# Layer-1 cross-attention scores from full-precision keys in two row halves of TensorE, two chunks to one exponential

**Profiler page.** How to read it: one execution, slowest core, us unless ns; L and a number is a source line. 1 busy time by engine, 2 the same in 40 slices (tenths; PEclk the granted TensorE clock), 3 DMA queues, 4 the chain that set the end, 5 groups by cost and what they waited for, 6 DMA issues and landing times.

```text
span 212.9 us, 3822 instructions; the slowest of 8 cores (210.0 to 212.9 us)
## 1 busy us (share of the span) xinstructions
PE 196.2 (92%) x1488; PEld 158.6 (74%) x1488; DVE 117.0 (55%) x216; ACT 133.1 (63%) x254; POOL 75.0 (35%) x83
## 2 busy tenths in 40 slices
PE   0298979899999999999999999999989999999995
PEld 0295968678788888878887894798857766777694
DVE  4027866977866565743233347645877476670031
ACT  6226546578688776677994793866556556456522
POOL 7501037994423314241452463348960000000010
PEclk9999999999999999999999999999999999999999
DMA  5899890000000000000000000000000000000000
GB/s 89 285 302 330 150 312 30 3 3 2 0 3 0 0 0 0 3 0 0 0 5 0 0 0 3 0 0 3 2 0 3 0 3 0 3 0 5 0 0 15
DMA packets 3458, 8.27 MB, mean 39 GB/s; under 512 B 784, under 2 KB 1408, under 8 KB 3440
## 3 DMA queue, kind: packets, MB, share of 16 engines
q1 hardware_dynamic: 3152, 7.94, 12.9%
q10 hardware_dynamic: 288, 0.08, 0.2%
HBM read 7.96 MB, written 0.07 MB: 38 GB/s over the span
## 4 chain that ended last, share of the span: by engine, by line
PE 80%; DVE 11%; DMA 4%; ACT 2%; issue 1%; POOL 0%; ACTq 0%; DVEq 0%; POOLq 0%
PE ps L613 8%; PE ps L517 7%; PE ps L670 5%; PE ps L606 5%; PE ps L603 4%; PE ps L651 4%; PE ps L653 4%; PE ps L604 4%; PE ps L652 4%; DMA cols<-in_cols 4%; DVE pmax L544 3%; PE ps L345 3%; DVE pmax L537 3%; PE ps L1093 2%; PE ps L1092 2%; PE ps L289 2%
## 5 line engine op out<-in xcount | busy, mean ns | idle before, releaser
L623 ACT ACTIVATE pT<-ps 125x448 f32<-125x448 f32 x80 | 42.8, 544 | 25.5 <-PE ps L613 23.7
L544 DVE TENSOR_REDUCE pmax<-ps 112x1 f32<-112x500 f32 (+1 forms) x66 | 43.1, 677 | 20.5 <-PE ps L517 20.5
L631 POOL TENSOR_TENSOR p_lo<-pT,p_hi 125x448 fp32r<-125x448 f32 x20 | 23.8, 1192 | 41.1 <-ACT p_hi L627 41.1
L627 ACT CAST p_hi<-pT 125x448 fp32r<-125x448 f32 x48 | 27.3, 568 | 1.4
L517 PE MATMUL ps<-c_hi,q_hi 99*112 99x500 f32 (+1 forms) x66 | 26.2, 402 | 1.0
L316 POOL TENSOR_TENSOR rstd<-var,neg_half 128x1 f32<-128x1 f32 x6 | 3.3, 558 | 66.1 <-DVE var L298 66.0
L631 DVE TENSOR_TENSOR p_lo<-pT,p_hi 125x448 fp32r<-125x448 f32 x28 | 18.2, 651 | 12.3 <-ACT p_hi L627 12.0
L606 PE MATMUL ps<-qk_hi,k_hl 128*125 128x448 f32 x48 | 19.0, 399 | 0.0
L603 PE MATMUL ps<-q_lo,c_hi 96*125 96x448 f32 x48 | 18.2, 380 | 0.0
L613 PE MATMUL ps<-q_lo,c_hi 99*125 99x448 f32 x48 | 17.9, 372 | 0.4 <-ACT q_lo L592 0.3
L651 PE MATMUL ps<-p_hi,cv_hi 125*97 125x448 f32 x48 | 17.7, 369 | 0.0
(11 more groups left out here) (188 smaller groups left out, 396.0 us busy)
## 6 DMA issues: line engine op xcount, KB each, us to landing
ctxa<-in_ctx SPq DMA_DIRECT2D x2, 594.0 KB, 11.8
full<-in_full SPq DMA_DIRECT2D x1, 622.0 KB, 13.3
sa_wq<-in_sa_wq SPq DMA_DIRECT2D x1, 512.0 KB, 7.3
sa_wk<-in_sa_wk SPq DMA_DIRECT2D x1, 512.0 KB, 8.1
sa_wv<-in_sa_wv SPq DMA_DIRECT2D x1, 512.0 KB, 9.4
sa_wo<-in_sa_wo SPq DMA_DIRECT2D x1, 512.0 KB, 10.5
ca_wq<-in_ca_wq SPq DMA_DIRECT2D x1, 512.0 KB, 14.2
ca_wo<-in_ca_wo SPq DMA_DIRECT2D x1, 512.0 KB, 18.4
```

What stands on the lines that cost most here:

```text
L544: dve.tensor_reduce(pmax[0:w, u % B, t, i % NB:i % NB + 1], ps[0:w, g % 2, 0:BLK], AX.X, ALU.max).then_inc(sem(n + ".free"), 1)
L623: act.activation(pT[g % (DEPTH, PAIR_DEPTH)[layer]][:, :], ps[0:KP, 2 + g % 3, 0:HS], ACT.Exp, scale=scale).then_inc(sem(n + ".p"), 1)
L627: act.copy(p_hi[g % DEPTH][:, :], pT[g % DEPTH][:, :]).then_inc(sem("ca0.ph"), 1)
L631: eng.tensor_tensor(p_lo[g % DEPTH][:, :], pT[g % DEPTH][:, :], p_hi[g % DEPTH][:, :].bitcast(F32), ALU.subtract).then_inc(sem("ca0" + sig ...
```

**Timings so far.**

| what | value |
|---|---|
| time, median of 3 runs (range) | 213.81 us (213.55 to 214.29) |
| profiled execution, its own time | 214.7 us |
| its span on the slowest core | 212.9 us |
| granted TensorE clock, cores 0 to 7 | 0.999 to 1.000 of full speed |
| busy share: TensorE, weight loads | 92%, 74% |
| busy share: VectorE, ScalarE, GpSimd | 55%, 63%, 35% |
| chain that ended last, by engine | TensorE 80%, VectorE 11%, DMA 4%, ScalarE 2% |
| one exponential of 448 columns | 544 ns, 96 of them in both layers |

**Computes.**

```python
h = _layernorm(x, ln2_w, ln2_b)
q = (h @ q_w + q_b).reshape(B, T, H, HD).transpose(0, 2, 1, 3)
k = (enc @ k_w + k_b).reshape(B, S, H, HD).transpose(0, 2, 1, 3)
v = (enc @ v_w + v_b).reshape(B, S, H, HD).transpose(0, 2, 1, 3)
attn = jnp.einsum('bhtd,bhsd->bhts', q, k) * scale
attn = jnp.where(enc_mask[:, None, None, :], neg, attn)
attn = jax.nn.softmax(attn, axis=-1)
ca = jnp.einsum('bhts,bhsd->bhtd', attn, v).transpose(0, 2, 1, 3).reshape(B, T, C)
x = x + ca @ out_w + out_b
```

**Modification.** The queries of a unit are laid out in 128 rows: two halves of 64 rows, each with four heads of 8 dimensions, a row for the shift by the maximum and a row for the key mask. The keys have the same rows (the weights write a one for the shift row and the mask penalty for the mask row). Scores of a chunk are two f32 products, one in each half of TensorE's rows, 64 rows by 224 query columns, each to a bank of its own; two chunks are side by side in two banks, and one exponential takes both. The maxima are fp32r products of the same halves with rounded copies of keys and queries, two pieces at a time. The shift is added by VectorE to the whole query tile. The products that took the queries back to context space go, as do the split of the keys and one of their two copies. Within a step of two chunks, the value products of the step two before are issued first, then the scores, then two pieces of maxima. The diff, cut:

```diff
-        q_m = q_bd[:, :].rearrange("p (u h s) -> p u h s", u=UNITS, h=PAIRS)
-        q_hi = sb("q_hi", [CA, UNITS, PAIRS, S], F32R)
-        q_lo = sb("q_lo", [CA, UNITS, PAIRS, S], F32R)
+        q_rows = q_bd[:, :].rearrange("p (t u h s) -> p t u h s", t=2, u=UNITS, h=TILE_HEADS)
+        q_base, q_full = q_rows[:, 0], q_rows[:, 1]
+        q_r = sb("q_r", [128, UNITS, TILE_HEADS, S], F32R)
+        n4 = sb("n4", [128, 2, 128])
         pmax, nmax = sb("pmax", [128, B, BATCH_TILES, NB + 1]), sb("nmax", [128, B, BATCH_TILES])
...
         vals = sb("vals", [KP, B, NC, PAIRS, TILE_COLS])
-        qk_hi = sb("qk_hi", [128, UNITS, PAIRS, S], F32R)
-        qk_lo = sb("qk_lo", [128, UNITS, PAIRS, S], F32R)
+        k_r = sb("k_r", [128, UNITS, T], F32R)
 
         col, at = {}, 0
...
+        def exp_pair_act(act, p):
+
+            act.wait_ge(*upto("ca1.s", p + 1))
+            if p >= PAIR_DEPTH:
+                act.wait_ge(*upto("ca1.pv", p - PAIR_DEPTH + 1))
+            act.activation(pT_pair[p % PAIR_DEPTH].rearrange("p (j x) -> p j x", j=2),
+                           ps[0:KP, SCORE_BANKS[p % 2]:SCORE_BANKS[p % 2] + 2, 0:HS], ACT.Exp, scale=scale1
+                           ).then_inc(sem("ca1.p"), 1)
 
...
-        def value_pair_pe(pe, g):
-
-            u, c = g // NC, g % NC
+        def value_pair_pe(pe, n):
+
+            u, c = 2 * n // NC, 2 * n % NC + 1
             e, b = u // B, u % B
-            pe.wait_ge(*upto("ca1.p", g + 1))
+            pe.wait_ge(*upto("ca1.p", n + 1))
...
             if c == 1 and u >= 2:
                 pe.wait_ge(*upto("ca1.o", u - 1))
             for k in (c - 1, c):
-                p = pT[(g - c + k) % PAIR_DEPTH]
                 for t in range(GROUPS):
+                    at = (t // 2 * 2 + (k + 1 - c)) * 2 * QT + t % 2 * QT
                     mm = pe.matmul(ps[TILE_COLS * t:TILE_COLS * (t + 1), 6 + u % 2, 0:QT],
-                                   vals[:, b, k, GROUPS * e + t, :], p[:, t * QT:(t + 1) * QT],
+                                   vals[:, b, k, GROUPS * e + t, :], pT_pair[n % PAIR_DEPTH][:, at:at + QT],
                                    start=(k == 0), stop=(k == NC - 1))
...
+        def cross1_pe(pe):
+
+            for p in range(NC * UNITS // 2):
+                u, c = 2 * p // NC, 2 * p % NC
+                if p >= 2:
+                    value_pair_pe(pe, p - 2)
+                scores1_pair_pe(pe, p)
+                if u + 1 < UNITS and c == LAST_PAIR:
+                    shift1_pe(pe, u + 1)
+                maxima1_pair_pe(pe, p + 1)
+                if 2 * p == PICKS_AT:
+                    pick_pe(pe, 0, None)
+                if 2 * p == LAST_PICKS_AT:
+                    pick_pe(pe, 1, 0)
+            value_pair_pe(pe, NC * UNITS // 2 - 2)
+            value_pair_pe(pe, NC * UNITS // 2 - 1)
+            keep_clock_pe(pe, 3, 4)
+            pick_pe(pe, 1, 1)
+            project_cross1_pe(pe)
 
...
+        def cross1_act(act):
+            for p in range(NC * UNITS // 2):
+                u, c = 2 * p // NC, 2 * p % NC
+                exp_pair_act(act, p)
+                if u > 0 and c == PAIR_OUT_AT:
+                    output_act(act, 1, u - 1)
+            output_act(act, 1, UNITS - 1)
+
...
+        def cross1_dve(dve):
+            maxima1_pair_dve(dve, 0)
+            for p in range(NC * UNITS // 2):
+                u, c = 2 * p // NC, 2 * p % NC
+                if u + 1 < UNITS and c == LAST_PAIR:
+                    negated1_dve(dve, u + 1)
+                    shift1_dve(dve, u + 1)
+                maxima1_pair_dve(dve, p + 1)
+                if 2 * p == PICKS_AT:
                     picked_dve(dve, 0)
-            if layer == 0:
-                low(dve, NC * UNITS - 1, ".pl")
-                for j in (2, 3):
-                    heads0_cross_dve(dve, j)
-            else:
-                picked_dve(dve, 1)
-                headsT1_dve(dve)
+            picked_dve(dve, 1)
+            headsT1_dve(dve)
...
         def first_query1_dve(dve):
 
             dve.wait_ge(*upto("ca1.q", 1))
-            dve.scalar_tensor_tensor(qk_hi[:, 0, :, :], ps[:, 7, 0:S].unsqueeze(1).broadcast_to([128, PAIRS, S]),
-                                     col["q_b_twice"][:, 0:1],
-                                     hmask2[:, :].unsqueeze(2).broadcast_to([128, PAIRS, S]), ALU.add, ALU.mult
-                                     ).then_inc(sem("ca1.qk"), 1)
+            dve.scalar_tensor_tensor(q_r[:, 0, :, :], spread(ps[:, 7, of_tokens(0)]), col["q_b_rows"][:, 0:1],
+                                     head_rows(), ALU.add, ALU.mult).then_inc(sem("ca1.qr"), 1)
 
...
-        def masked_query1_pool(pool, u):
+                               bias=col["q_b_rows"][:, e:e + 1]).then_inc(sem("ca1.qs"), 1)
+
+        def query_rows_pool(pool, u):
             e, b = u // B, u % B
             pool.wait_ge(*upto("ca1.qs", e + 1))
-            pool.tensor_tensor(q_m[:, place(u), :, :],
-                               qT[:, 1 + e, b * SLOT:b * SLOT + S].unsqueeze(1).broadcast_to([128, PAIRS, S]),
-                               hmask2[:, :].unsqueeze(2).broadcast_to([128, PAIRS, S]),
-                               ALU.mult).then_inc(sem("ca1.qm"), 1)
-
-        def high_query1_act(act, u):
-            act.wait_ge(*upto("ca1.qm", u + 1))
-            act.copy(unit(qk_hi, u, 128), unit(q_m, u, 128)).then_inc(sem("ca1.qk"), 1)
-
-        def low_query1_pool(pool, u):
-            pool.wait_ge(*upto("ca1.qk", u + 1))
-            pool.wait_ge(*upto("ca1.qm", u + 1))
-            pool.tensor_tensor(unit(qk_lo, u, 128), unit(q_m, u, 128), unit(qk_hi, u, 128).bitcast(F32), ALU.subtract
-                               ).then_inc(sem("ca1.ql"), 1)
-
-        def query_bank(u, lo):
-            return (2, 5 - u)[lo] if u < B else 5
-
-        def context_queries1_pe(pe, u, lo):
-
-            if lo:
-                pe.wait_ge(*upto("ca1.ql", u + 1))
+            pool.tensor_tensor(q_base[:, u, :, :], spread(qT[:, 1 + e, of_tokens(b)]), head_rows(), ALU.mult
+                               ).then_inc(sem("ca1.qb"), 1)
+
+        def rounded_query1_act(act, u):
+            act.wait_ge(*upto("ca1.qb", u + 1))
+            act.copy(q_r[:, u, :, :], q_base[:, u, :, :]).then_inc(sem("ca1.qr"), 1)
+
...
+        def row_tile(t, j, u):
+
+            return t[half(j), u, :, :].rearrange("p h s -> p (h s)")
+
+        def piece1(i):
+
+            j, pair, k = i % 2, i // 2 // NB, i // 2 % NB
+            return j, pair, k, 2 * j + pair
+
+        def maximum1_pe(pe, u, i, bank):
+
+            j, pair, k, t = piece1(i)
+            pe.matmul(ps[0:QT, bank, 0:BLK], row_tile(q_r, j, u)[:, pair * QT:(pair + 1) * QT],
+                      k_r[half(j), u, k * BLK:(k + 1) * BLK], start=True, stop=True).then_inc(sem("ca1.piece"), 1)
+
+        def pair1(slot):
+
+            for i in (2 * slot, 2 * slot + 1):
+                yield 1 + i // MAXIMA, i % MAXIMA
+
+        def maxima1_pair_pe(pe, slot):
+
+            if slot >= (UNITS - 1) * MAXIMA // 2:
+                return
+            for u, i in pair1(slot):
+                g = pieces(1, u) + i
+                if i == 0:
+                    pe.wait_ge(*upto("ca1.qr", u + 1))
+                    pe.wait_ge(*upto("keys.r", NB * (u + 1)))
+                pe.wait_ge(*upto("ca1.free", g - 1))
+                maximum1_pe(pe, u, i, g % 2)
+
+        def maxima1_pair_dve(dve, slot):
+            if slot >= (UNITS - 1) * MAXIMA // 2:
+                return
+            for u, i in pair1(slot):
+                j, pair, k, t = piece1(i)
+                g = pieces(1, u) + i
+                dve.wait_ge(*upto("ca1.piece", g + 1))
+                dve.tensor_reduce(pmax[0:QT, u % B, t, k:k + 1], ps[0:QT, g % 2, 0:BLK], AX.X, ALU.max
+                                  ).then_inc(sem("ca1.free"), 1)
+
...
+        def negated1_dve(dve, u):
+
+            dve.wait_ge(*upto("ca1.free", pieces(1, u) + MAXIMA))
+            if u > 0:
+                dve.wait_ge(*upto("ca1.piece", pieces(1, u)))
             else:
-                pe.wait_ge(*upto("ca1.qk", u + 1))
-            if u >= B:
-                if lo:
...
+        def shift1_pe(pe, u):
+
+            g = pieces(1, u) + MAXIMA
+            pe.wait_ge(*upto("ca1.neg", u + 1))
+            pe.wait_ge(*upto("ca1.free", g - 1))
+            for pair in range(2):
+                mm = pe.matmul(ps[:, g % 2, pair * QT:(pair + 1) * QT], n4[0:QT, pair, :], ident[0:QT, 0:QT],
+                               start=True, stop=True)
+            mm.then_inc(sem("ca1.piece"), 1)
+
+        def shift1_dve(dve, u):
+
+            g = pieces(1, u) + MAXIMA
+            dve.wait_ge(*upto("ca1.piece", g + 1))
+            dve.wait_ge(*upto("ca1.qb", u + 1))
+            dve.tensor_tensor(q_full[:, u, :, :].rearrange("p h s -> p (h s)"), ps[:, g % 2, 0:2 * QT],
```

(160 more changed lines are left out.)

172 lines of the change are left out of this document (64 added, 108 removed).

**After the run.** New time over old: 0.9971, so close to no change.

The changed kernel took 213.38 us (median of 20 runs) beside 214.02 us for the kernel before on the same chip (20 runs): ratio 0.9971, 95% interval 0.9960 to 0.9983. That is 0.6 us faster, where 7.0 us were forecast. The profiled execution spans 211.6 us on its slowest core, and every core was granted 0.999 to 1.000 of the full clock. The profiled execution of the kernel before, 214.7 us, was 0.7 us above its median, so the two profiles lie 1.3 us apart and the medians 0.6 us.

The account below looks back on a forecast made before the run. TensorE was taken to set the pace in layer 1's cross-attention, VectorE's row maxima close behind; savings of 3.9 + 1.4 + 1.5 + 0.5 - 0.3 = 7.0 us gave 206.8 us, range 201 to 211.5 us.

Parts of the forecast that it names:

- the scores in two row halves overlap: Layer 1 cross-attention scores: if the two row halves run together, a chunk costs 0.385 us, 0.05 us less for two chunks.
- The rival in which they do not overlap: Row-half products run apart: 48 chunks pay 0.36 us more, 17 us, maxima's gain goes, about 226 us; slower given 0.12.
- The maxima's products: Products for the maxima pair up in the row halves: 0.22 us instead of 0.45 us for two chunks.
- a step inside a unit: Two-chunk step: 1.44 us of products plus the same surplus, 1.8 us against 2.07 us; with shift, 1.3 us saved per unit.
- 0.3 us for the handover: Added to each 10.8 us unit for the larger shift, with 0.35 us a step kept as handover and waiting.
- the last unit saves 1.4 us: Last unit, 10.8 us before and without maxima: at 1.55 us a step it saves 1.4 us.
- the lead-in saves 1.5 us: Lead-in loses its first context product and copy, and its maxima become bound by VectorE: 1.5 us saved.
- the small terms: Fewer key copies on ScalarE may give 0.5 us; the longer last exponential costs 0.3 us.
- fewer key copies: Fewer key copies on ScalarE may save 0.5 us.
- The last exponential: The longer exponential at the end costs 0.3 us.

**Why the prediction was right or wrong.**

**The main cause.** The change was forecast to save 7.0 us and saved 0.6 us (213.38 us against 214.02 us), because the time that the new products save on TensorE is spent on going back and forth between forms of product, and on a handover between units that is no longer hidden, in which TensorE and VectorE wait for each other. Each visit of TensorE to value products in column quarters adds about 0.14 us to their streaming, and each visit to scores in row halves 0.20 us. With a step's value products split in two halves, so that 22 more round trips are made with the same products, the kernel took 219.77 us, 6.7 us more: 0.31 us a trip. The kernel before pays the same price: its first score product behind value products takes 0.40 us, the others 0.20 us. But it makes a trip for every four chunks, the changed one for every two: 12 more, by this price about 4 us (an estimate). The prediction had put nothing down for them.

By the two profiles, 1.3 us apart, 5.7 us of the 7.0 us are missing: 1.9 us in units 0 to 2, 1.9 us in the last unit with its longer exponential, 2.2 us in the lead-in, less 0.3 us from an earlier start.

The Trainium skill, TensorEngine Tiling (Array Packing), says under Tiling Modes that a change of the tiling mode drains TensorE, not a change of tile alone. The trace agrees in kind: the 0.34 us come with each round trip, with one chunk in a visit as with two, and value products that follow each other in different column quarters, or scores and maxima in the same row halves, pay nothing of the kind (0.90 us for the value products of four chunks, 0.22 us for a pair of maxima behind scores).

**Right: the scores in two row halves overlap.** They were forecast at 0.385 us a chunk if the halves run together, and stream in 0.37 us (0.95 us for two chunks, 0.58 us for one). The rival in which they do not overlap, put at 226 us, did not come true (its own terms, 17 us and the 4 us of the maxima, would have made it 228 us). The maxima's products pair up too, at 0.22 to 0.35 us for two inside a unit, where 0.22 us was forecast. But before, two fp32r products took 0.41 us, so the gain is 0.04 us a chunk, less than the 0.10 us a chunk of the visit (0.20 us over two chunks, where the kernel before spread it over four).

**Right by luck: a step inside a unit.** Forecast 1.8 us, 1.44 us of products and 0.35 us of handover and waiting, kept as it was; in the trace value products follow each other every 1.71 to 1.82 us (at 169.79, 171.50 and 173.32 us). But what fills the step is not handover and waiting. Value products took 0.52 us instead of 0.45 us and scores 0.95 us instead of 0.77 us, which is the visits, and a pair of maxima up to 0.13 us more than forecast. In the kernel before the 0.35 us was something else, 2.1 us a unit: about 0.6 us of visits to scores (three of 0.20 us), 0.4 us of shift products, and for the rest waits for VectorE, mostly for the banks of the maxima (weight loads stood 3.7 us for them between 155 and 190 us).

**Wrong: 0.3 us for the handover.** The prediction took 0.35 us a step as handover and waiting of the kernel before, kept that, and added 0.3 us a unit for the larger shift. In the changed kernel the visits and the waits for the banks of the maxima fill that surplus, and the handover comes on top. In the kernel before the maxima ended two chunks before the unit's end, and the shift ran beside scores (0.4 us of shift products, and weight loads waited for its row for 0.7 us in two handovers). Now the last maxima are reduced during the last step, and shift products, VectorE's add and the second maxima piece, whose bank the shift holds, follow one another on the chain: 0.71, 0.40 and 0.48 us. Value products at 173.32 us are followed, two steps on, by those at 178.24 us: 4.92 us, of which a plain step is 1.7 us, so the step with the handover takes 3.2 us, 1.5 us more than a plain one, in each of three units. So units 1 and 2 take 12.0 us, not 11.1 us. With the reductions inside the units cut to half the columns a unit still took 11.57 us and the kernel 211.51 us, so the length of the reductions accounts for 0.4 us a unit; the add was still waited for. To put value products under the wait for the add was worth nothing (213.33 us): the next maxima then waited for two reductions of VectorE, 1.26 us. A handover hidden two chunks early, as before, was not tried, so what it would give stays open.

**Wrong: the last unit saves 1.4 us.** It lost 0.8 us. The 10.8 us from which I took six plain steps of 1.55 us (which leaves 1.5 us, not 1.4 us) is the whole unit, 1.79 us a step, with the shift products, the products that pick out the heads and the tail in it. Plain steps compare as 1.41 us before (value products of four chunks at 192.76 and 195.58 us) and 1.47 us after (194.32 and 195.79 us), so a step got no shorter, and six of them took 0.4 us more. On the chain the shift products also take 0.3 us more, the last exponential 0.4 us more and the picking products 0.2 us more; the stretch has one chunk's scores less, 0.4 us. That plain steps did not get shorter is the price of the visits: with value products grouped for two steps the last unit took 11.27 us instead of 12.16 us. In the other units the same edit made the steps uneven, TensorE waited for the two banks of the maxima, and the kernel as a whole took 214.88 us. Grouping with half reductions took 210.53 us, 1.4 us less than half reductions alone, 0.8 us of it in the last unit and 0.4 us in unit 0.

**Wrong: the lead-in saves 1.5 us.** It lost 0.7 us. I expected its maxima to become bound by VectorE, 1.2 us for two pieces, once the context products were gone. They already were: in the timeline of the kernel before the six reductions follow each other with one gap of 0.26 us.

```profile
146.06 4.77 DVE L537 TENSOR_REDUCE pmax<-ps 112x2 f32<-112x1000 f32 x4 [2.01 <-PE ps L528]
...
151.09 2.31 DVE L537 TENSOR_REDUCE pmax<-ps 112x2 f32<-112x1000 f32 x2 [0.26 <-PE ps L528]
```

So little but an earlier start was to be had: the first reduction came 3.18 us after the start of the query product before and 2.76 us after it now. What that gave was lost again. Pairs of maxima came every 1.48 us, because each pair sat between products of full rows and paid for both changes: 0.41 us for the pair, and 0.32 us for the value product behind it where the next ones take 0.22 us; VectorE then stood idle for 1.2 us in all between its six reductions. With two pairs in a row the kernel took 212.63 us, 0.8 us less, and the shift came 0.79 us earlier. Even so the lead-in took 10.66 us, only 0.1 us less than before.

**About right: the small terms.** The query product starts 0.84 us earlier, where 0.5 us was forecast for fewer key copies (the two profiles are of different cores). The last exponential takes 0.93 us on the chain, 0.38 us more than one of 448 columns; 0.3 us was forecast. The 16 us that ScalarE and the 14 us that GpSimd lost in busy time show no other gain on the chain.

**What to carry to other kernels.**

Price a product by its streaming time and by the visit: where TensorE goes between column quarters, row halves and full rows, each visit here had a fixed price of 0.14 to 0.20 us, so fewer and longer visits are worth more than a product that is 10% shorter. Compare a plain step with a plain step, never with a stage's time over its number of steps, and ask for each wait that was hidden before what hides it in the new order. Before counting on a stage to become bound by another engine, look whether that engine already runs there without gaps, as VectorE did in the lead-in (0.26 us of gaps in 7.3 us). When steps are made longer on one engine, look at the two-buffer exchange with the next one: grouped value products saved 0.9 us where there was no such exchange and cost 2.1 us over the whole kernel.

**What the runs showed of the hardware that was not expected.**

Two f32 products in the two row halves of TensorE run fully side by side: two chunks' scores, eight matmul records, stream in 0.76 us when scores follow scores (1.71 us for sixteen records against 0.95 us for eight). One such product alone would take 0.385 us by the 0.22 us that 128 columns take in full rows (an estimate), so the four would take 1.54 us in a row. The change between forms has a price that no busy share shows: 0.34 us a round trip between column quarters and row halves, found alike from the kernel with split value products (0.33 and 0.58 us against 0.52 and 0.95 us) and, within 0.01 us, from the one with grouped ones (0.90 and 1.71 us). TensorE counts as 92% busy in both profiles.
